# One projection for two, chunked low weight halves, a shared layer-norm write and idle TensorE products in a cross-attention and mixture-of-experts kernel

**Profiler page.** How to read it: one execution, slowest core, us unless ns; L and a number is a source line. 1 busy time by engine, 2 the same in 40 slices (tenths; PEclk the granted TensorE clock), 3 DMA queues, 4 the chain that set the end, 5 groups by cost and what they waited for, 6 DMA issues and landing times.

```text
span 652.6 us, 9388 instructions
## 1 busy us (share of the span) xinstructions
PE 551.3 (84%) x2681; PEld 300.0 (46%) x2682; DVE 338.4 (52%) x784; ACT 223.5 (34%) x423; POOL 266.6 (41%) x369
## 2 busy tenths in 40 slices
PE   5002499889998899879989899999999999999990
PEld 2002344434443444334444466566565665665650
DVE  1788379745889578866996323223223222222220
ACT  3770346691741364244612212112112122121110
POOL 2546450822246253653512234444344344444322
PEclk9655699998999999999979999999999999999995
DMA  7400793032000500032041634434435444344332
GB/s 278 158 1 0 282 394 114 1 128 65 18 1 2 194 1 1 1 130 88 5 173 33 196 71 73 88 65 79 81 64 80 80 67 80 78 70 82 57 45 37
DMA packets 31115, 56.45 MB, mean 86 GB/s; under 512 B 2280, under 2 KB 12776, under 8 KB 31088
## 3 DMA queue, kind: packets, MB, share of 16 engines
q0 software_dynamic: 8736, 20.45, 17.9%
q1 hardware_dynamic: 20768, 34.89, 15.0%
q10 hardware_dynamic: 1584, 0.79, 0.5%
HBM read 37.24 MB, written 18.87 MB: 86 GB/s over the span
## 4 chain that ended last, share of the span: by engine, by line
PE 65%; DVE 13%; POOL 6%; ACT 6%; DMA 4%; issue 4%; POOLq 0%; SPq 0%; DVEq 0%; ACTq 0%
PE ps L1244 21%; PE ps L1164 16%; PE ps L1261 14%; ACT w_sb L568 3%; PE ps L1175 3%; PE ps L1187 3%; POOL room L431 2%; DMA out<-room,ridx 2%; PE ps L1119 2%; PE ps L1253 2%; PE ps L1111 2%; DVE junk L710 1%; DVE st L799 1%; PE ps L1182 1%; POOL sc L426 1%
## 5 line engine op out<-in xcount | busy, mean ns | idle before, releaser
L1244 PE MATMUL ps<-w_sb,room 128*128 x936 | 146.0, 312 | 2.7 <-DVE room L991 2.7
L1164 PE MATMUL ps<-arena 128*128 128x512 f16 (+1 forms) x576 | 127.3, 383 | 0.0
L1244 PEld LDWEIGHTS ps<-w_sb,room 128*128 128x128 f16 x936 | 91.1, 98 | 68.8 <-issue 24.6
L1261 PE MATMUL ps<-arena,room 128*128 (+1 forms) x234 | 106.8, 593 | 0.0
L630 ACT ACTIVATE room<-ps,scl 128x352 f32<-128x352 f32 x39 | 21.6, 554 | 212.7 <-PE ps L1244 212.7
L1069 DVE SCALAR_TENSOR_TENSOR room<-ps,scl,room 128x352 f32<-128x352 f32 x39 | 22.7, 583 | 132.5 <-ACT room L630 132.5
L1175 PE MATMUL ps<-sw_sb,arena 128*128 128x512 f32 x192 | 91.0, 617 | 0.0
L1164 PEld LDWEIGHTS ps<-arena 128*128 128x128 f16 (+1 forms) x576 | 57.6, 101 | 69.4 <-issue 5.7
L481 POOL DMA_INDIRECT out<-room,ridx x39 | 62.5, 1602 | 63.7 <-DVE room L1078 60.9
L468 POOL DMA_INDIRECT room<-z_rows,gidx x39 | 40.8, 1046 | 60.2 <-PE ps L1187 57.7
L1078 DVE TENSOR_SCALAR room<-ps,room 128x512 f32<-128x512 f32 x39 | 29.2, 750 | 67.1 <-PE ps L1261 60.3
(11 more groups left out here) (194 smaller groups left out, 695.7 us busy)
## 6 DMA issues: line engine op xcount, KB each, us to landing
w_sb<-in_L_ffn_w SPq DMA_DIRECT2D x16, 704.0 KB, 7.9
arena<-in_x SPq DMA_DIRECT2D x4, 1024.0 KB, 8.9
z_rows<-room SPq DMA_DIRECT2D x4, 1024.0 KB, 4.3
out<-arena SPq DMA_DIRECT2D x4, 1024.0 KB, 5.9
arena<-in_L_ffn_w SPq DMA_DIRECT2D x8, 512.0 KB, 5.1
w_sb<-in_L_ffn_sw SPq DMA_DIRECT2D x2, 1408.0 KB, 8.8
arena<-in_L_ffn_w SPq DMA_DIRECT2D x8, 192.0 KB, 5.6
sw_sb<-in_L_ffn_sw SPq DMA_DIRECT2D x1, 1280.0 KB, 16.1
```

The source lines that it names most:

```text
L1164: ins = pe.matmul(bank(HG0 + 2 * (c % 2) + a)[0:m], sw13_v[:, a, k, hw, c * P:c * P + m], zT[b % 2][:, hz, k, :], start=(k == 0 and hw == ...
L1244: ins = pe.matmul(bank(EH + 2 * par + a)[:, 0:FI], zgT[par][:, hz, k, :], w13_v[:, bass.ds(e + E * a, 1), k, hw, :].rearrange("p a i -> p ...
L1261: ins = pe.matmul(bank(EY + par), hgT[par][0:m, c, :], w2_v[0:m, bass.ds(e, 1), c, :].rearrange("p a n -> p (a n)"), start=(c == 0), stop= ...
```

**Timings so far.**

| engine | busy us | share of the span |
|---|---|---|
| TensorE | 551.3 | 84% |
| VectorE | 338.4 | 52% |
| GpSimd | 266.6 | 41% |
| ScalarE | 223.5 | 34% |

**Reference program.**

```python
Q, K = h @ Wq.T, h @ Wk.T                       # h: context, 512 x 128 per batch
sim = Q K^T / (sqrt(32) * 4)                    # summed over the heads: one 512 x 512 product
A = sigmoid(sim) * (sim >= 153rd largest of its row)
x = x + (1 - gamma) * layernorm(x) + gamma * (A + A^T) / 2
z = layernorm(x)
x = x + moe(z) + (silu(z @ sw1) * (z @ sw3)) @ sw2
```

**Patch.**

- Wq and Wk are multiplied into one 128 x 128 matrix `wm` once; per batch one product with the context (`gT`) replaces `qT` and `kT`, and the similarities are `gT` against `cT`.
- The low halves of the shared weights are made on VectorE chunk by chunk (chunk 0 before `low_z(0)`, the others inside batch 0's shared stage), and `shared_up` takes the products with the low weights last. The expert weight loads begin once the shared weights are squared, in another order; the three blocks whose room the shared weights occupy come last, after all twelve low pieces, and stand ahead of the first store of z in the transfer queue's program.
- z rows: VectorE adds epsilon, GpSimd makes the factors and writes tiles 0 and 1, ScalarE tiles 2 and 3. For batches 1 to 3 ScalarE does so at step 6 of the stage before.
- TensorE runs idle float16 products of the identity (`warm(n)`, 256 columns each, into bank 6 of PSUM) in the head of batch 0.

```diff
@@ -111,8 +111,7 @@
         cT = in_room(2 * NT * N + N, N)
-        qT = in_room(2 * NT * N, N)
-        kT = in_room(2 * NT * N + 2 * N, N)
+        gT = in_room(2 * NT * N + 2 * N, N)
@@ -121,9 +120,10 @@
         ident = sb("ident", [P, P])
+        ident16 = ident[:].bitcast(F16)
         wqk = sw2_sb[:, 0, 0:2 * DC].rearrange("p (a d) -> p a d", a=2)
-        wT = sb("wT", [P, 2, DC])
+        wm = sb("wm", [P, DC])
         gw_in = sw2_sb[0:E, 1, :]
@@ -211,6 +213,7 @@
         ACT_TILES = {True: 2, False: 2}
+        NORM_POOL, NORM_ACT = (0, 1), (2, 3)
@@ -224,6 +227,8 @@
+
+        LOADED = [*range(3, 2 * E), 0, 1, 2]
@@ -282,13 +287,14 @@
             sp.dma_start(sw2_sb[0:FS - full * P, full, :], sw2[full * P:FS]).then_inc(sm("sw2_in"), 16)
-            sp.wait_ge(sm("sw_low"), 2)
-            sp.wait_ge(sm("sw_high"), 2)
-            for g in range(2 * E):
+            sp.wait_ge(sm("squared"), 3)
+            for n, g in enumerate(LOADED):
                 src = (w1, w3)[g // E][g % E]
-                if g >= 4:
-                    sp.wait_ge(sm(f"w13_in{g % 4}"), 16 * (g // 4))
-                sp.dma_start(w13_in[:, g + 1], src.rearrange("(k p) i -> p k i", p=P)).then_inc(sm(f"w13_in{g % 4}"), 16)
+                if g + 1 < 4:
+                    sp.wait_ge(sm("sw_low"), 2 * SC)
+                if n >= 4:
+                    sp.wait_ge(sm(f"w13_in{n % 4}"), 16 * (n // 4))
+                sp.dma_start(w13_in[:, g + 1], src.rearrange("(k p) i -> p k i", p=P)).then_inc(sm(f"w13_in{n % 4}"), 16)
             for b in range(B):
@@ -422,15 +426,14 @@
-                gp.wait_ge(sm("stats2"), NT * (b + 1))
-                link(gp.tensor_scalar(sc2[:, 0, :], mv2[:, :, 1], LN_EPS, None, ALU.add))
+                gp.wait_ge(sm("spread_set"), b + 1)
                 link(gp.tensor_tensor(sc2[:, 1, :], sc2[:, 0, :], mhalf[:], ALU.pow))
                 link(gp.tensor_tensor(sc2[:, 0, :], sc2[:, 1, :], mv2[:, :, 0], ALU.mult))
-                link(gp.tensor_scalar(sc2[:, 2, :], sc2[:, 0, :], -1.0, None, ALU.mult))
-                for t in range(NT):
+                gp.tensor_scalar(sc2[:, 2, :], sc2[:, 0, :], -1.0, None, ALU.mult).then_inc(sm("norm_set"), 1)
+                gp.wait_ge(sm("norm_set"), b + 1)
+                for t in NORM_POOL:
                     gp.tensor_scalar(z[:, t, :], x1[b % 2][:, t, :], sc2[:, 1, t:t + 1], sc2[:, 2, t:t + 1],
@@ -504,20 +507,16 @@
             act.wait_ge(sm("w_psum"), 1)
-            act.copy(wT[:], ps[:, 0, 0:2 * DC].rearrange("p (a d) -> p a d", a=2)).then_inc(sm("w_ev"), 1)
+            act.copy(wm[:], ps[:, 0, 0:DC]).then_inc(sm("w_ev"), 1)
             act.copy(gwT[:], ps[:, 1, 0:KC * E].rearrange("p (k e) -> p k e", e=E)).then_inc(sm("w_ev"), 1)
...
                 if b:
-                    act.wait_ge(sm("qk_made"), 2 * b)
+                    act.wait_ge(sm("sim_made"), NT * b)
                 act.copy(cT, bank(HG0)).then_inc(sm("cT_done"), 1)
-                act.wait_ge(sm("qk_made"), 2 * b + 1)
-                if b:
-                    act.wait_ge(sm("sim_made"), NT * b)
-                act.copy(qT, bank(HG0 + 1)).then_inc(sm("qk_done"), 1)
-                act.wait_ge(sm("qk_made"), 2 * b + 2)
-                act.copy(kT, bank(HG0 + 2)).then_inc(sm("qk_done"), 1)
+                act.wait_ge(sm("g_made"), b + 1)
+                act.copy(gT, bank(HG0 + 1)).then_inc(sm("g_done"), 1)
                 if b == 0:
@@ -545,6 +544,12 @@
+            def normed(b):
+                act.wait_ge(sm("norm_set"), b + 1)
+                for t in NORM_ACT:
+                    act.activation(z[:, t, :], x1[b % 2][:, t, :], ACT.Identity, scale=sc2[:, 1, t:t + 1],
+                                   bias=sc2[:, 2, t:t + 1]).then_inc(sm("z_done"), 1)
+
@@ -561,10 +566,12 @@
-            def square_expert(g):
-                act.wait_ge(sm(f"w13_in{g % 4}"), 16 * (g // 4 + 1))
-                if g:
-                    act.wait_ge(sm("squared"), 3 + g)
+            def square_expert(n):
+                g = LOADED[n]
+                act.wait_ge(sm(f"w13_in{n % 4}"), 16 * (n // 4 + 1))
+                act.wait_ge(sm("sw_low"), 2 * SC)
+                if n:
+                    act.wait_ge(sm("squared"), 3 + n)
                 act.activation(w13_in[:, 0], w13_in[:, g + 1], ACT.Square, accum_out=wsq[:, 3 + g:4 + g]).then_inc(sm("squared"), 1)
@@ -600,6 +607,7 @@
             tanh(0)
+            normed(0)
             turn_z(0)
@@ -617,6 +625,8 @@
                             tanh(b + 1)
+                        if s == 6:
+                            normed(b + 1)
                     for g in squares_at(b, s):
@@ -798,6 +808,8 @@
                     dve.bn_aggr(mv2[:, t, :], st1[:, t, :]).then_inc(sm("stats2"), 1)
+                dve.wait_ge(sm("stats2"), NT * (b + 1))
+                dve.tensor_scalar(sc2[:, 0, :], mv2[:, :, 1], LN_EPS, None, ALU.add).then_inc(sm("spread_set"), 1)
@@ -822,14 +834,16 @@
-            def low_shared():
-                for a in range(2):
-                    dve.wait_ge(sm("sw_high"), a + 1)
-                    dve.scalar_tensor_tensor(sw13_v[:, a, :, 1, :], sw13_in[:, a], scl[:, 0, 0:1], sw13_v[:, a, :, 0, :],
-                                             ALU.mult, ALU.subtract).then_inc(sm("sw_low"), 1)
+            def low_gate():
                 dve.wait_ge(sm("sw_high"), 3)
                 dve.scalar_tensor_tensor(gw16[:, :, 1, :], gwT[:], scl[:, 0, 0:1], gw16[:, :, 0, :],
-                                         ALU.mult, ALU.subtract).then_inc(sm("sw_low"), 1)
+                                         ALU.mult, ALU.subtract).then_inc(sm("gw_low"), 1)
+
+            def low_shared(c):
+                at = slice(c * P, c * P + chunk_rows(FS, c))
+                for a in range(2):
+                    dve.scalar_tensor_tensor(sw13_v[:, a, :, 1, at], sw13_in[:, a, :, at], scl[:, 0, 0:1], sw13_v[:, a, :, 0, at],
+                                             ALU.mult, ALU.subtract).then_inc(sm("sw_low"), 1)
@@ -1005,12 +1019,15 @@
             join(0)
-            low_shared()
+            low_gate()
+            low_shared(0)
             low_z(0)
...
                     sim_stats(b + 1)
+                    if b == 0:
+                        low_shared(1)
                     stats1(b + 1)
@@ -1018,6 +1035,8 @@
                         hidden(b, s)
+                        if b == 0 and s + 2 < SC:
+                            low_shared(s + 2)
                         if s == 0 and b + 1 < B:
@@ -1088,10 +1107,15 @@
         def _(pe):
+            def warm(n):
+
+                for _ in range(n):
+                    pe.matmul(bank(6)[:, 0:2 * P], ident16[:, 0:P], ident16, start=True, stop=True)
+
             pe.wait_ge(sm("ident_made"), 1)
+            warm(14)
             pe.wait_ge(sm("wq_in"), 48)
-            for a in range(2):
-                pe.transpose(ps[:, 0, a * DC:(a + 1) * DC], wqk[:, a, :], ident[:])
+            pe.matmul(ps[:, 0, 0:DC], wqk[:, 0, :], wqk[:, 1, :], start=True, stop=True)
             for k in range(KC):
@@ -1106,17 +1130,20 @@
                 ins.then_inc(sm("ctx_turned"), 1)
+                if b == 0:
+                    warm(4)
                 pe.wait_ge(sm("cT_done"), b + 1)
-                for a in range(2):
-                    pe.matmul(bank(HG0 + 1 + a), wT[:, a, :], cT, start=True, stop=True).then_inc(sm("qk_made"), 1)
+                pe.matmul(bank(HG0 + 1), wm[:], cT, start=True, stop=True).then_inc(sm("g_made"), 1)
+                if b == 0:
+                    warm(4)
...
                     pe.wait_ge(sm("zT_done"), KC * b)
-                pe.wait_ge(sm("qk_done"), 2 * (b + 1))
-                for t in range(NT):
-                    pe.matmul(bank((t + 3) % 4), qT[:, t * P:(t + 1) * P], kT, start=True, stop=True).then_inc(sm("sim_made"), 1)
+                pe.wait_ge(sm("g_done"), b + 1)
+                for t in range(NT):
+                    pe.matmul(bank((t + 3) % 4), gT[:, t * P:(t + 1) * P], cT, start=True, stop=True).then_inc(sm("sim_made"), 1)
@@ -1160,9 +1187,15 @@
                     for k in range(KC):
-                        for hw, hz in ((0, 0), (0, 1), (1, 0)):
-                            ins = pe.matmul(bank(HG0 + 2 * (c % 2) + a)[0:m], sw13_v[:, a, k, hw, c * P:c * P + m],
-                                            zT[b % 2][:, hz, k, :], start=(k == 0 and hw == hz), stop=(k == KC - 1 and hw == 1))
+                        for hz in range(2):
+                            pe.matmul(bank(HG0 + 2 * (c % 2) + a)[0:m], sw13_v[:, a, k, 0, c * P:c * P + m],
+                                      zT[b % 2][:, hz, k, :], start=(k == 0 and hz == 0), stop=False)
+                if b == 0:
+                    pe.wait_ge(sm("sw_low"), 2 * (c + 1))
+                for a in range(2):
+                    for k in range(KC):
+                        ins = pe.matmul(bank(HG0 + 2 * (c % 2) + a)[0:m], sw13_v[:, a, k, 1, c * P:c * P + m],
```

(27 more changed lines are left out.)

**Outcome.** Run time went up by 3.0%.

The changed kernel takes 677.61 us (median of 4 runs), the kernel before 657.12 us beside it: a ratio of 1.0305, with a 95% interval of 1.0273 to 1.0337. It is 20.5 us slower. The profiled executions differ by 23.7 us (676.3 against 652.6 us of span).

What follows compares the result with a forecast made beforehand. The prediction took batch 0's head as a serial chain that gains and its shared stage as the loss, with TensorE waiting for z's copies: -10 + 12.5 + 4 + 2.4 = +9 us, so 664 us, range 655 to 672; slower 0.77.

Steps and rivals of the forecast that it cites:

- head of batch 0 saved: Head of batch 0, a serial chain: about 10 us saved, 7 without the clock.
- ScalarE's wait and the squares behind z's factors, batch 0's stage: Batch 0's shared stage: 13 squares wait behind the new z write, so z's copies start near 158, 12.5 us later.
- z's factors of batch 1 later, counted from the stage's start: Batch 0's shared stage: more VectorE work and the first z store behind three loads delay the pick; 4 us added.
- from the copies to batch 1's stage: saved projection against a cold clock: Batch 0's shared stage: the saved projection and a cold clock cancel.
- stages of batches 1 and 2: High and low splits queue behind the z write: 1.2 us each, one projection less counted, 2.4 in the sum.
- added VectorE work: Batch 0's shared stage: VectorE has some 3 us more work before batch 1's pick.
- earlier similarities: Head of batch 0: projections about 2.8 us earlier, but ScalarE squares shared weights until 19.5 us, leaving 0.4 us.
- z's norm: Head of batch 0: shorter power, z rows on two engines; z complete some 5 us after statistics, not 10.7: 6 us.
- a held clock: Head of batch 0: idle products let mask's and z's transposes run as in batch 1, worth 1.2 and 1.5 us.
- the single projection: Head of batch 0: one projection less gives 1.0 us.

**Why the prediction was right in direction and wrong in size.**

The forecast was 664 us, in a range of 655 to 672; the kernel takes 677.61 us. The forecast said slower, and named the main cause with its size. Two terms of its sum failed: z's factors of batch 1 came 9.8 us later and not 4, because the first store of z landed later than forecast, and the stages of batches 1 and 2 grew by 7.7 us and not 2.4.

**The main cause.** In the shared stage of batch 0, the new write of batch 1's z stands in ScalarE's program ahead of 13 squares of expert weights. It has to wait for z's factors (the layer norm's scale and shift), and so do the squares, which ran beside the mask and the norm before. ScalarE idled 11.03 us before its tiles of z, and the copies of z that TensorE needs came 21.8 us after the factors instead of 9.0. With z of batches 1 to 3 given back to GpSimd alone, and nothing else changed, the kernel took 657.26 us, 20 us less than the change and the same as the kernel before (1.0003, interval 0.9974 to 1.0032). The Trainium skill says on the page "PSUM — Partial Sum Buffer", under "Engine vs sequencer instructions", that "ScalarE/VectorE/GpSimdE queues are strict FIFO". The trace agrees: ScalarE stood idle for those 11.03 us with 20 us of squares behind the wait.

**The terms, step by step** (forecast against measured in the two profiled executions, which lie 23.7 us apart; the medians lie 20.5 us apart):

| step of the sum | forecast us | measured us |
|---|---|---|
| head of batch 0 saved | -10 | -7.6 |
| ScalarE's wait and the squares behind z's factors, batch 0's stage | +12.5 | +12.8 |
| z's factors of batch 1 later, counted from the stage's start | +4 | +9.8 |
| from the copies to batch 1's stage: saved projection against a cold clock | 0 | +1.0 |
| stages of batches 1 and 2 | +2.4 | +7.7 |
| batch 3 and the experts | 0 | 0.0 |
| sum | +9 | +23.7 |

- *ScalarE's order, 12.5 us.* The forecast let the 13 squares run only behind the factors and the z write. It was right in mechanism and size: 21.8 less 9.0 is 12.8 us.
- *The factors, 4 us.* This is the term that failed by most. VectorE's pick of batch 1's threshold writes into z's buffer and waits until the first store of z has landed. The forecast saw that this store would stand behind three loads of expert weights that wait for the last low piece of the shared weights. It put that piece 24.5 us after the stage's start and the pick 8 us later, at 32.5 (near 109 and 117 us on the old time scale). Measured, the loads were issued 26.6 us after the start and the store landed 11.2 us after that, so the pick came at 38.0. The three loads and the store are 3.2 MB together; the store took 9.7 us to land where the quickest of the four took 4.3. With the store put ahead of the loads alone, the pick came at 31.8 us, 6.2 earlier, and the kernel took 673.91 us. The other 4.0 us of the pick (31.8 against 27.8 before) were in the forecast as some 3 us of added VectorE work. The low pieces take 6.5 us of VectorE in that stretch; that they are the cause was argued from the order of VectorE's program and not tried by a run of its own. The Trainium skill's page "DMA: Bandwidth & Descriptors" says under "Queues, rings and completion order" that on each DMA engine descriptors are consumed in ring order. The trace agrees, with 9.7 us to landing for the store behind the loads and 4.3 us for the quickest one.
- *Batches 1 and 2, 1.2 us each.* The forecast counted the splits of weights into high and low halves that queue behind z's write on ScalarE, less one saved projection per stage. The stages grew by 4.7 and 3.0 us. In batch 1's stage the logits came 1.9 us later. Left out was the slow clock behind the longer pause: the similarities of the next batch took 6.42 us, with a granted clock of 0.59 from 241 to 248 us, against 3.70 us at 1.00 before. Batch 2's stage has no projection to save, and its gate product came 3.0 us later. At the end of batch 0's stage the forecast did count a cold clock, and let the saved projection pay for it; there the sum missed by 1.0 us. With both waits taken away (z of batches 1 to 3 on GpSimd, the store ahead of the loads) the similarities at the end of batch 0's stage took 3.70 us again, at a granted clock of 1.00.
- *The head, 10 us.* The forecast was 0.4 us from earlier similarities, 6 from z's norm, 2.7 from a held clock and 1.0 from the single projection. z's norm gave 7.0 us (10.7 to 3.7 us from the last statistics to the whole of z). The single projection gave about 1.0 us as forecast. ScalarE began on the first similarities 0.4 us earlier (19.62 against 20.02 us), as forecast, but the mask's transposes began 0.4 us later (54.70 against 54.31). The 2.7 us put on a held clock did not come: the transposes of mask and z took 3.69 and 3.52 us (3.69 and 3.61 before), with a granted clock of 0.50 around the first of them. Without any idle product they took 3.66 and 3.44 us. In the profile with z of batches 1 to 3 on GpSimd, whose head is the same, z's transposes did run in 1.97 us, but the similarities behind them then took 5.40 instead of 3.70 us.

**What the two waits hide.** With z of batches 1 to 3 on GpSimd and the first store of z ahead of the late loads the kernel took 651.47 us, 0.9911 of the time before (0.988 to 0.9943). Batch 0's stage then took 75.6 us. The excess over the 72.4 us of before was 23.6 us with both waits, 19.1 with ScalarE's alone, 12.1 with the store's alone and 3.2 with neither: over the 3.2 us, ScalarE's order alone costs 15.9, the late store alone 8.9 and both 20.4. They cost more apart than together in the main because either one brings the slow clock, and it is paid once: the projection and the similarities that end batch 0's stage took together 8.5 us with ScalarE's alone, 8.3 with the store's alone, 8.0 with both and 4.8 with neither.

**What to carry to other kernels.**

Before work is moved to a less busy engine, look at what stands behind it in that engine's program: an operation that must wait takes all later work with it, and 1.5 us of z write cost 20 us here, though ScalarE was busy for only a third of the span. The same holds for a transfer queue: a wait put ahead of one transfer delays the store behind it, and the buffer that this store must release. Price a wait on TensorE's path with the slow clock that follows the pause, from a row at that clock.

**What the runs showed of the hardware.**

- Idle products did not settle where the clock falls. In the changed kernel 24 of them ran from 58.17 us and 14 more in two groups up to 65.26 us; the granted clock was 0.99 from 59 to 66 us and still fell to 0.50 from 66 to 68 us, under z's transposes (3.52 us). With the same head and z of batches 1 to 3 on GpSimd it was 1.00 there (1.97 us) and 0.50 from 72 to 75 us, under the similarities (5.40 us). With the early store, the transposes took 2.99 and 3.02 us in two profiles. Between 20 and 45 us, with groups of 12, the clock of the changed kernel was 0.83 on the mean, against 0.50 without idle products.
- GpSimd's power of 4 values per row took 3.79 us beside VectorE operations of 3.1 us each (128 x 2816), and 1.04 us beside operations of 0.7 us (128 x 512). The Trainium skill's "GPSIMD Engine Reference" says under "1. Specifications" that GpSimd's SBUF interfaces are shared with VectorE, with contention where a VectorE instruction has two SBUF inputs. The first number agrees; the second shows no such cost beside short operations of the same kind.
- The weights of the shared up product landed at either 14.2 to 14.3 or 16.2 to 16.3 us in the six profiled executions, three each, which moves the start of all that follows by 2 us. What decides it is not known.
